# A transformer layer on one core: another order of the first steps, and the second pair's norm on ScalarE

**Profile.** One profiled execution on the slowest core, in us unless ns is written; L12 is line 12 of the kernel. 1 busy time (PEld: TensorE's weight loads), 2 busy tenths in 40 slices (PEclk: granted clock), 3 DMA queues, 4 the chain that ended last, 5 costly groups with the idle time before them and its releaser, 6 DMA issues.

```text
span 157.3 us, 3061 instructions
## 1 busy us (share of the span) xinstructions
PE 132.0 (84%) x882; PEld 107.2 (68%) x882; DVE 130.2 (83%) x552; ACT 111.1 (71%) x372; POOL 85.0 (54%) x143
## 2 busy tenths in 40 slices
PE   0989589999899999999999999999999699157040
PEld 1567468887798788879878987888798488036010
DVE  6888879997979999999899987998888897844602
ACT  3566468969796997899699969997994795240130
POOL 5322527607475958686677758784665424524211
PEclk9999999999999999999999999999999999955555
DMA  4622420000000002000200020010001001001001
GB/s 101 198 80 86 116 67 6 0 0 0 6 0 2 0 0 71 0 0 2 71 2 0 2 69 0 0 67 6 0 2 67 4 0 67 0 0 67 2 0 67
DMA packets 5266, 4.83 MB, mean 31 GB/s; under 512 B 594, under 2 KB 5250, under 8 KB 5250
## 3 DMA queue, kind: packets, MB, share of 16 engines
q1 hardware_dynamic: 5104, 4.51, 9.2%
q10 hardware_dynamic: 146, 0.13, 0.3%
HBM read 2.54 MB, written 2.10 MB: 29 GB/s over the span
## 4 chain that ended last, share of the span: by engine, by line
PE 70%; DVE 13%; ACT 7%; POOL 4%; issue 2%; DMA 2%; POOLq 1%; DVEq 0%; ACTq 0%
PE ps_s L950 10%; PE ps_a L970 8%; PE ps_z L991 7%; PE ps_b L970 5%; PE ps_c L970 5%; PE ps_a L960 4%; PE ps_z L1004 4%; PE ps_b L960 3%; PE ps_s L981 2%; PE ps_c L960 2%; PE ps_s L939 2%; PE ps_d L927 2%; PE ps_d L929 2%; PE ps_d L928 2%; PE ps_b L920 2%
## 5 line engine op out<-in xcount | busy, mean ns | idle before, releaser
L355 ACT ACTIVATE probs<-ps_s,neg_max 128x256 f32<-128x256 f32 x64 | 27.1, 488 | 10.6 <-DVE neg_max L535 10.5
L535 DVE TENSOR_REDUCE neg_max<-ps_s 128x2 f32<-128x512 f32 x32 | 21.7, 682 | 1.1 <-PE ps_s L950 1.1
L950 PE MATMUL ps_s<-qk_t 64*128 64x256 f32 x128 | 18.1, 402 | 1.0 <-ACT probs L355 1.0
L970 PE MATMUL ps_a<-v_all,probs_t 128*128 128x129 f32 x128 | 17.6, 280 | 0.0
L970 PEld LDWEIGHTS ps_a<-v_all,probs_t 128*128 128x128 f32 x128 | 15.6, 191 | 2.3 <-issue 2.3
L991 PE MATMUL ps_z<-w_z,x_t 128*128 128x190 f32 x64 | 13.9, 352 | 2.2 <-DVE x_all L650 2.2
L650 DVE SCALAR_TENSOR_TENSOR x_all<-ps_z,rsz,x_all 128x128 f32<-128x128 f32 x32 | 9.4, 346 | 7.6 <-POOL rsz L263 7.6
L253 POOL TENSOR_TENSOR inv_norm<-norm,power 128x4 f32<-128x4 f32 x8 | 8.1, 1016 | 13.7 <-DVE norm L604 13.7
L950 PEld LDWEIGHTS ps_s<-qk_t 64*128 64x128 f32 x128 | 11.1, 186 | 6.1 <-issue 5.3
L555 DVE SCALAR_TENSOR_TENSOR x_all<-y_all,rsy,x_all 128x128 f32<-128x128 f32 x32 | 14.2, 463 | 1.1 <-POOL rsy L257 1.1
L257 POOL TENSOR_TENSOR rsy<-var_y,power 128x4 f32<-128x4 f32 x8 | 8.5, 1061 | 10.5 <-ACT sq_y L366 10.5
(11 more groups left out here) (255 smaller groups left out, 410.9 us busy)
## 6 DMA issues: line engine op xcount, KB each, us to landing
x_all<-x SPq DMA_DIRECT2D x7, 256.0 KB, 2.7
out<-x_all SPq DMA_DIRECT2D x7, 256.0 KB, 2.1
x_all<-x SPq DMA_DIRECT2D x2, 128.0 KB, 2.8
out<-x_all SPq DMA_DIRECT2D x2, 128.0 KB, 1.7
w_raw<-w_attn ACTq DMA_DIRECT2D x1, 128.0 KB, 2.8
w_raw<-w_attn SPq DMA_DIRECT2D x1, 128.0 KB, 2.9
bo_bp<-vectors SPq DMA_DIRECT2D x1, 80.0 KB, 3.5
ffn_raw<-w_ffn SPq DMA_DIRECT2D x1, 71.5 KB
```

The costliest lines, as they stand in the source:

```text
L355: last = act.activation(probs[:, u, j, :], ps_s[u % 2][:, j * T:(j + 1) * T], ACT.Exp, bias=neg_max[:, u, j:j + 1])
L535: dve.tensor_reduce(neg_max[:, u, :], ps_s[u % 2][:, :].rearrange("p (j k) -> p j k", j=TILES), AX.X, ALU.max, negate=True).then_inc(max_r ...
L950: last = pe.matmul(ps_s[h][:, j * T:(j + 1) * T], qk_t[r, b, 0, j * P:(j + 1) * P], qk_t[r, b, 1, :], start=True, stop=True)
L970: last = pe.matmul(unit_bank[u][:, j * VW:(j + 1) * VW], probs_t[:, u, i, j * P:(j + 1) * P], v_all[:, at:at + VW], start=(i == 0), stop=( ...
```

**Starting point.**

| what | value |
|---|---|
| time, median of 3 runs | 158.54 us (158.47 to 159.1) |
| the profiled execution's own time | 159.12 us |
| its span | 157.3 us |
| busy PE / DVE / ACT / POOL | 132.0 / 130.2 / 111.1 / 85.0 us |
| busy tenths of PE in the first ten of 40 slices | 0 9 8 9 5 8 9 9 9 9 |
| pair 0, first half: rows normalised, begin (line 735) | 6.34 us |
| its lower part, begin (line 718) | 8.14 us |
| angles, begin (line 743) | 7.26 us |
| `turned` copied on ACT, begin (line 407) | 8.98 us |
| pair 0, second half: lower part, begin (line 718) | 12.79 us |
| pair 1's statistics on DVE, begin (line 503) | 13.13 us |
| pair 1's shift on DVE, begin (line 785) | 15.86 us |

**Reference program.**

```python
h = layernorm(x)
q, k, v = h @ Wq + bq, h @ Wk + bk, h @ Wv + bv         # 2 heads, 64 each
# the last 32 columns of each head of q and k are rotated:
ang = pos * base ** (-i / 16) * 2 * pi / 255             # base from sigmoid(nrope_freq)
attn = softmax(q @ k.T / 8) @ v
x = x + layernorm(attn @ Wo + bo)
h = layernorm(x)
logits = l2norm(h @ Wp.T + bp) @ l2norm(sim) * exp(temp) # 4 experts, ranks 1, 2, 4, 8
x = x + layernorm(h @ W.T + top1 expert's low-rank product * its softmax weight)
```

**Modification.** Seven orders are changed, and four operations change their engine or place. DVE makes the first half's variance ahead of the frequencies' steps, and POOL raises it ahead of the frequencies. The diagonal of the frequencies, the angles and the variance of the second half move in DVE's order. PE turns the first rows ahead of the angle products, and takes the first projections ahead of the product for `turned`. ACT copies q and k of the first half ahead of `turned`. Pair 1's statistics are spread over DVE's earlier steps, one tile at a time. All four tiles of pair 1 are normalised on ACT, and DVE's first part of the later weights comes behind the shift. Pair 1's transposed rows are copied ahead of the first values.

```diff
--- before.py
+++ after.py
@@ -270,11 +270,14 @@
                 pool.tensor_tensor(eps2[:, :], ve2[:, :], eps[:, :], ALU.mult)
                 pool.tensor_tensor(least2[:, :], ve2[:, :], tiny[:, :], ALU.mult).then_inc(least_ready, 1)
 
+            def first_factors(k):
+                pool.wait_ge(var0, k + 1)
+                pool.tensor_tensor(rs1[:, 0, half(k)], ve1[:, 0, half(k)], power[:, half(k)], ALU.pow).then_inc(rstd0, 1)
+
+            first_factors(0)
             pool.wait_ge(base_ready, 1)
             pool.tensor_tensor(freq_c[:, 3:4], freq_c[:, 2:3], expo[:, :], ALU.pow).then_inc(inv_ready, 1)
-            for k in range(2):
-                pool.wait_ge(var0, k + 1)
-                pool.tensor_tensor(rs1[:, 0, half(k)], ve1[:, 0, half(k)], power[:, half(k)], ALU.pow).then_inc(rstd0, 1)
+            first_factors(1)
             pool.wait_ge(late_loaded, 32)
             pool.tensor_copy(bv_wide[:, :], bv_col[:, :].to_broadcast([P, P])).then_inc(bv_ready, 1)
             norm_rows(1)
@@ -328,7 +331,7 @@
                                v0_bank[k][:, :].rearrange("p (h c) -> p h c", c=E), ACT.Copy).then_inc(v_out, 2)
 
             def normalise(n):
-                for t in (2, 3):
+                for t in (2, 3) if n > 1 else range(PT):
                     act.activation(xn[:, t, :], x_all[:, rows(n, t)], ACT.Identity,
                                    bias=nm1[:, n % 2, t:t + 1], scale=rs1[:, n % 2, t:t + 1]).then_inc(xn_ready, 1)
 
@@ -403,9 +406,9 @@
             act.activation(wo_spare[:, :], w_raw[:, 3 * E:4 * E], ACT.Copy, scale=-1.0 / E, accum_out=mean_w[:, 0:1]).then_inc(wo_sum, 1)
             act.wait_ge(wo_sum, 1)
             act.activation(wo_c[:, :], w_raw[:, 3 * E:4 * E], ACT.Identity, bias=mean_w[:, 0:1]).then_inc(wo_ready, 1)
+            qk_first(0)
             act.wait_ge(fold_turn, 1)
             act.activation(turned[:, :], ps_z0[:, 0:P], ACT.Copy).then_inc(turned_out, 1)
-            qk_first(0)
             act.activation(spare[:, :], eps[:, 0:1], ACT.Exp)
             up_first(1)
             act.wait_ge(fold_v, 1)
@@ -422,8 +425,8 @@
                 if now:
                     exps(a, 0)
                 if a == 0:
+                    rows_up(1)
                     v_first(0)
-                    rows_up(1)
                     v_first(1)
                 if now:
                     qkt_copy(a, 1)
@@ -719,32 +722,34 @@
                                   xn_up0[:, half(k), :].rearrange("p t c -> p (t c)").bitcast(F32), ALU.subtract).then_inc(xt0_low, 1)
 
             first_stats(0)
+            first_variance(0)
             dve.wait_ge(scal_loaded, 16)
             dve.tensor_scalar(heat[:, 1:2], scal[:, 0:1], CLAMP_MAX, None, ALU.min).then_inc(heat_in, 1)
             dve.wait_ge(freq_exp, 1)
             link(dve.tensor_scalar(freq_c[:, 1:2], freq_c[:, 0:1], 1.0, None, ALU.add), rope_link)
             link(dve.reciprocal(freq_c[:, 1:2], freq_c[:, 1:2]), rope_link)
             dve.tensor_scalar(freq_c[:, 2:3], freq_c[:, 1:2], BASE_SPAN, BASE_LOW, ALU.mult, ALU.add).then_inc(base_ready, 1)
-            first_variance(0)
-            dve.wait_ge(inv_ready, 1)
-            dve.tensor_scalar(freq_d[:, :], ident[0:ROT, 0:ROT], freq_c[:, 3:4], None, ALU.mult).then_inc(diag_ready, 1)
-            first_stats(1)
             first_shift(0)
             dve.wait_ge(shift0, 1)
             for t in (0, 1):
                 last = dve.tensor_scalar(xn[:, t, :], x_all[:, rows(0, t)], rs1[:, 0, t:t + 1], nm1[:, 0, t:t + 1],
                                          ALU.mult, ALU.add)
             last.then_inc(xna_ready, 1)
+            dve.wait_ge(inv_ready, 1)
+            dve.tensor_scalar(freq_d[:, :], ident[0:ROT, 0:ROT], freq_c[:, 3:4], None, ALU.mult).then_inc(diag_ready, 1)
             dve.wait_ge(wqk_up, 1)
             dve.scalar_tensor_tensor(w_low[:, 0:E], ps_a[:, 0:E], QK_SCALE, w_up[:, 0:E].bitcast(F32), ALU.mult, ALU.subtract)
             dve.tensor_tensor(w_low[:, E:2 * E], ps_a[:, E:2 * E], w_up[:, E:2 * E].bitcast(F32), ALU.subtract).then_inc(wqk_ready, 1)
+            first_stats(1)
+            first_low(0)
+            first_variance(1)
+            stats(1, 0)
             lim = 3.1415925
             dve.wait_ge(angle_mm, 1)
             link(dve.tensor_scalar(angle[:, 0, :, :].rearrange("p j i -> p (j i)"), ps_z1[:, 0:TILES * ROT], -math.pi, -lim,
                                    ALU.add, ALU.max), rope_link)
             dve.tensor_scalar(angle[:, 1, :, :], angle[:, 0, :, :], lim, None, ALU.min).then_inc(angles_ready, 1)
-            first_low(0)
-            first_variance(1)
+            stats(1, 1)
 
             dve.wait_ge(waves_ready, 1)
             link(dve.tensor_tensor(waves[:, 2, :, :], waves[:, 1, :, :], waves[:, 1, :, :], ALU.mult), rope_link)
@@ -768,9 +773,9 @@
                                    ALU.mult), rope0_link)
             link(dve.tensor_tensor(spatial, spatial, cos_x[:, :, :, :, :].rearrange("p t g h i -> p (t g) (h i)"), ALU.mult), rope0_link)
             dve.tensor_tensor(spatial, spatial, turn[:, 0, :, :, :].rearrange("p g h i -> p g (h i)"), ALU.add).then_inc(rope0_done, 1)
+            stats(1, 2)
             first_low(1)
-            for t in range(PT):
-                stats(1, t)
+            stats(1, 3)
             gap(1)
             mean(1)
             variance(1)
@@ -778,16 +783,12 @@
             dve.tensor_tensor(w_low[:, 2 * E:3 * E], ps_z1[:, 0:E], w_up[:, 2 * E:3 * E].bitcast(F32), ALU.subtract)
             dve.tensor_tensor(w_low[:, 3 * E:4 * E], ps_z0[:, 0:E], w_up[:, 3 * E:4 * E].bitcast(F32), ALU.subtract).then_inc(wv_ready, 1)
             link(dve.tensor_tensor(bias_y[:, :], ps_z1[:, E:2 * E], bo_bp[:, 0:E], ALU.add), bias_read)
-            later_weights(0)
             dve.wait_ge(link1, 3)
             dve.wait_ge(pool1, 1)
             for t in range(PT):
                 last = dve.tensor_scalar(nm1[:, 1, t:t + 1], mean1[:, 1, t:t + 1], rs1[:, 1, t:t + 1], 1.0, ALU.mult, ALU.add)
             last.then_inc(shift1, 1)
-            dve.wait_ge(shift1, 1)
-            for t in (0, 1):
-                dve.tensor_scalar(xn[:, t, :], x_all[:, rows(1, t)], rs1[:, 1, t:t + 1], nm1[:, 1, t:t + 1],
-                                  ALU.mult, ALU.add).then_inc(xn_ready, 1)
+            later_weights(0)
 
             for a in PASSES:
                 now, nxt, far, last_, done = has(a), has(a + 1), has(a + 2), has(a - 1), has(a - 2)
@@ -1055,14 +1056,14 @@
             pe.matmul(ps_a[:, 0:2 * E], mean_row[:, :], bias_qk[:, :], start=True, stop=False)
             pe.wait_ge(wqk_loaded, 16)
             pe.matmul(ps_a[:, 0:2 * E], centre[:, :], w_raw[:, 0:2 * E], start=False, stop=True).then_inc(fold_qk, 1)
+            first_turn(0)
             pe.wait_ge(diag_ready, 1)
             for j in range(TILES):
                 last = pe.matmul(ps_z1[:, j * ROT:(j + 1) * ROT], pos[:, j, :], freq_d[:, :], start=True, stop=True)
             last.then_inc(angle_mm, 1)
-            first_turn(0)
+            first_qk(0)
             pe.wait_ge(wvo_loaded, 16)
             pe.matmul(ps_z0[:, 0:P], w_raw[:, 2 * E:3 * E], centre[:, :], start=True, stop=True).then_inc(fold_turn, 1)
-            first_qk(0)
             pe.wait_ge(turned_out, 1)
             pe.wait_ge(wo_ready, 1)
             pe.wait_ge(bv_ready, 1)
```

**Effect.** New time over old: 0.9954, so close to no change.

The changed kernel took 158.25 us (median of 20 runs, 158.05 to 158.37); the kernel before, run beside it, took 159.03 us (20 runs, 157.77 to 159.39). The ratio is 0.9954, with a 95% interval of 0.9944 to 0.9964. That is about 0.73 us of 159.03, a gain of 0.46%. The executions of some of these kernels fall into two groups about 0.5 us apart (of 28 of the kernel before beside the experiments, 4 took 158.41 to 158.65 us and 24 took 158.82 to 159.29), so medians and ratios are blurred by some tenths of a us, and starts read in the traces carry the comparison.

The account below looks back on a forecast made before the run. PE was taken as busy without a gap once pair 1's first projection begins (21.46 us). 0 to +0.5 us ahead, minus 0.5 behind, possibly another -0.5 from shorter products, made about -0.3: 158.2 us, range 157.2 to 159.1.

Parts of the forecast that it names:

- the steps behind the shift: From pair 1's shift to its first projection: norm on ACT, earlier exponentials and upper rows, minus 0.5 us.
- those ahead of it: Up to pair 1's shift: first rows about 0.5 us earlier, not kept; shift ends 0 to 0.5 us later.
- The step that failed: Behind pair 1's shift: PE's queue to the transposition ended at 20.94 lets only about 0.5 us through.
- The early orders: Up front: first rows and projections about 0.5 us earlier, gain lost; pair 1's shift ends 0 to 0.5 us later.
- The slides: Ahead of pair 1's shift: waves 8.01 to about 9.5, `turned` 8.98 to about 11.1, second half's transposition about 1 us later.
- The norm's move: Behind pair 1's shift: four tiles on ACT about 1.75 us, no gain by itself; DVE freed for the first maximum.
- The way to slower: Late angles hold rope and both transpositions over 1.5 us, exponentials behind four norms: 159.5 us; slower by over 0.5%, chance 0.14.
- Shorter products earlier: On PE, working longer without a gap from 6.5 us on: products get short earlier, another -0.5 us.

Follow-up runs that it names:

- the late orders alone: Kernel before with pair 1's four tiles normalised on ACT, DVE's first later weights behind the shift, and pair 1's transposed rows copied before the first values: 158.16 us, ratio 0.9947.
- the norm's move alone: Kernel before with only pair 1's four tiles normalised on ACT and DVE's first later weights behind the shift: 158.32 us beside 159.05, ratio 0.9964.
- the early orders alone: Changed kernel with pair 1's norm, DVE's first later weights and the transposed rows' copy put back as before: 158.91 us beside 159.05, ratio 0.9982.
- the rows' copy alone: Kernel before with only pair 1's transposed rows copied ahead of the first values on ACT: 158.6 us beside 159.05, ratio 0.9968.

**Why the prediction was right in its range and too small in its sum.**

**The main cause of the measured outcome.** The gain comes from the orders behind pair 1's shift. With the norm on ACT, DVE's later weights behind the shift, and the rows' copy ahead of the values, and nothing of the early orders, the kernel took 158.16 us beside 159.05 (ratio 0.9947), as much as the whole change won (158.25 beside 159.03, ratio 0.9954). Pair 1's first projection began at 20.73 us in that run, at 20.70 in the changed kernel, and at 21.46 before. From there on PE is the engine that sets the pace (busy for 14.00 of 14.00 us from 26 to 40 us in both kernels), and the lead lasts: it is 0.91 us at the last copy of transposed probabilities (130.04 beside 130.95 us).

**The forecast.** It said 158.2 us in a range of 157.2 to 159.1, and most likely within 0.5%; the measured time is 158.25 us and the gain 0.46%. But it reckoned with 0.3 us of gain from 158.54 us, and the gain measured side by side was 0.73 us. That the level agrees to 0.05 us is luck: the kernel before stood at 159.03 us in those runs and not at 158.54, and that made up for a sum that was too small. About half of what it lacks is in the steps behind the shift (0.76 us measured, 0.5 reckoned), the other half in those ahead of it (a loss of 0.02 us measured, 0 to 0.5 reckoned).

**The step that failed.** The prediction said that the gain behind the shift is capped: PE's own queue, up to the transposition of q and k that ended at 20.94 us, lets only about 0.5 us of it through. That term was mis-sized: 0.76 us came through. The lower part came 1.09 us sooner (19.54 instead of 20.63 us), as was said, but the end of a transposition was taken as the earliest start of the next product. The trace of the changed kernel shows the transposition at 20.29 us with 0.66 us of length, and the projection beginning at 20.70 us, inside it: PE works its matmuls overlapped, so a queue is to be counted from start to start. Counted so, the queue from pair 1's transposition to its first projection is 2.50 us in the changed kernel, 2.49 with the late orders alone and 2.50 with the norm's move alone; before, it was 3.26 us, because PE waited for the lower part. PE's queue does set the limit, as the prediction said, but at 20.70 us and not at 20.94.

**The early orders.** The prediction said that the first rows come about 0.5 us sooner and that this is not kept, since the waves and then `turned` come late, so that pair 1's shift ends 0 to 0.5 us later. The first lower part came 0.52 us sooner, and the shift began 0.02 us later: right, at the favourable edge. The slides were put too large: the waves went to 9.19 and not 9.5 us, `turned` to 10.64 and not 11.1, and the second half's lower part came 0.58 us late and not 1. With the early orders alone the kernel took 158.91 us beside 159.05 (ratio 0.9982, 0.9966 to 0.9999). The prediction's reason for the loss, that `turned` comes late, is shown by one order put back: with the product and the copy of `turned` again ahead of the first projections and the copy of q and k, and all else as changed, the shift began at 15.47 instead of 15.88 us, the projection at 20.27 instead of 20.70, and the kernel took 157.83 us beside 158.98 (ratio 0.9930). The q and k that were copied 0.2 us sooner for this (10.17 beside 10.37 us) won nothing, as DVE took up the rotation only at 11.22 us, behind the second half's norm.

**The norm's move.** The prediction said that four tiles on ACT take about 1.75 us and win nothing by themselves, and that the gain is DVE's freedom to take the first maximum meanwhile. They took 1.65 us, and pair 1's transposition stayed at 18.20 us. The first maximum began at 17.45 instead of 18.07 us and the exponentials at 18.18 instead of 18.78. The maximum could have begun sooner still: in the changed kernel it waited for PE's scores, whose eight products took 2.00 us instead of 1.13 in this execution. That cost nothing, as ACT was at the norm until 18.15 us. With this move alone the projection began at 20.75 us and the kernel took 158.32 us beside 159.05 (ratio 0.9964). What the prediction did not ask is why DVE needed 1.68 us for two tiles, where it took 0.60 for two of pair 0. POOL's rotation was the reason: with the rotation held back until the four tiles were done, the same two took 0.60 us, and the kernel took 157.92 us beside 158.98 (ratio 0.9936), with none of the change in it. So the change moves DVE's work out of POOL's way, and holding back POOL's work does so too. The rotation then ended at 19.93 us, and the transposition that needs it began at 19.99, 0.29 us behind the start of the product ahead of it, where it is 0.19 us in the kernel before: the rotation held it by about 0.1 us. That cost nothing, since the projection waited for the lower part, which ended at 20.39 us. Whether this and the change together would win more was not run.

**The way to slower.** The prediction gave a loss a chance, by late angles that hold the rotation and both transpositions by over 1.5 us, and by exponentials pushed behind four norms. The rotation of the first half moved by 0.15 us (11.07 to 11.22) and the transposition of its q and k by 0.24 (12.47 to 12.71), and the exponentials came sooner, so neither came about.

**Shorter products earlier.** The prediction allowed another 0.5 us if PE's products got short sooner. They didn't: in the profiled executions, those of 256 columns begin 0.12 us apart from 14.05 us on in the kernel before, are still 0.21 us apart past 15 us in the changed kernel, and 0.12 us apart only from 17.57 us on. This had no share in the gain: with the late orders alone they get short at 16.18 us, and pair 1's transposition still begins at 18.24 us beside 18.20.

**What to carry to other kernels.**

Find the instruction behind which the busiest engine has no more gaps, and value each change of a prologue by what it does to that start; steps won ahead of it are worth nothing where another operand of the same stage now comes late. Count a queue of matmuls from start to start, not from the end of one to the start of the next. Check that a lead is kept by the start of a late instruction, since a stretch that a window shows as full can still lose or win tenths of a us. Where one instruction takes far longer than its like elsewhere in the same trace, look at what the other engines do in the same stretch before moving the work.

**What the runs showed of the hardware.**

An elementwise instruction of DVE on SBUF can be held until a POOL instruction ends. Two tiles of 128x128 took 1.68 us beside POOL's rotation and 0.60 us without it, beside the same work on ACT. The smallest case is in the changed kernel, in its timeline:

```profile
16.33 0.73 POOL L242 TENSOR_TENSOR turn<-qk,sin_x 128x256 f32<-128x256 f32 x1 [0.58 <-ACT qk L323]
16.38 0.69 DVE L665 TENSOR_TENSOR sim_sq<-sim_raw 32x4 f32<-32x4 f32 x1
```

A product of 32x4 elements took 0.69 us where it took 0.15 before, and both instructions end together, at 17.06 and 17.07 us. The first maximum, which reads PSUM, wasn't held: its two halves took 1.29 us beside POOL's rotation in the changed kernel and 1.28 us with POOL idle before. The Trainium skill, in "SBUF — State Buffer", section "SBUF: two separate sides", says that DVE and GpSimd share one pair of SBUF ports as an exclusive lock, kept for a whole instruction, and that DVE wants it in its two-port modes, or with two inputs in SBUF while GpSimd's instruction reads SBUF too. The trace agrees: the product of 0.69 us reads `sim_raw` twice, POOL's reads `qk` and `sin_x`, and all of them lie in SBUF.

When PE's products become short doesn't follow from PE's instructions. The kernel before and the one with the late orders alone have the same instructions up to 15 us, begun within 0.06 us of each other up to 14 us, and in the profiled executions the products of 256 columns began every 0.12 us from 14.05 us in the one:

```profile
13.86 0.35 PE L1040 MATMUL ps_d<-w_low,xn_up 128*128 128x256 f32 x1
...
14.05 0.28 PE L1038 MATMUL ps_d<-w_up,xn_low 128*128 128x256 f32 x1
14.17 0.28 PE L1039 MATMUL ps_d<-w_up,xn_up 128*128 128x256 f32 x1
```

and in the other they were still 0.21 us apart then, and 0.12 apart only from 16.18 us:

```profile
14.12 0.41 PE L1034 MATMUL ps_d<-w_up,xn_low 128*128 128x256 f32 x1
14.34 0.41 PE L1035 MATMUL ps_d<-w_up,xn_up 128*128 128x256 f32 x1
...
16.18 0.28 PE L1035 MATMUL ps_c<-w_up,xn_up 128*128 128x256 f32 x1
16.30 0.28 PE L1036 MATMUL ps_c<-w_low,xn_up 128*128 128x256 f32 x1
```

The granted clock reads 1.00 throughout, but the distance of 0.21 us is close to twice 0.12, as with the lower of PE's two levels. The Trainium skill, in "TensorE: Matmul & The Clock Gate", part 1, says that how many products run slowly at the start differs between runs of one kernel. The traces agree.

Near the end of the kernel the granted clock does show PE's change of level. PE waits there for about 3.8 us (3.76 in the kernel before, until 137.20 us), and about then the granted clock falls from 1.00 to 0.50, the lower of PE's two levels. In the profiled executions of the kernels before and after it reads 0.50 from 137.0 us on; with the late orders alone it reads 1.00 up to 137.5. The same four products, in the kernel before, after, and with the late orders alone:

```profile
138.04 1.23 PE L1004 MATMUL ps_z<-wu_z,gated_t 64*128 64x256 f32 x4 [0.37 <-ACT gated_t L384]
```

```profile
136.97 1.23 PE L1005 MATMUL ps_z<-wu_z,gated_t 64*128 64x256 f32 x4 [0.37 <-ACT gated_t L387]
```

```profile
137.05 0.70 PE L1000 MATMUL ps_z<-wu_z,gated_t 64*128 64x256 f32 x4 [0.37 <-ACT gated_t L384]
```

From the last copy of transposed probabilities to the end of the span, the kernel before took 26.35 us, the changed one 26.16, and the one with the late orders alone 25.68. With the rows' copy alone, where the clock also reads 1.00 up to 137.5 us, it was 25.83. In these traces a later fall of the clock went with an end about 0.5 us shorter, whatever was won at the start.
